# Attention and expert layer on eight cores: value weights by quarters, joins in two parts, and attention rows turned by SyncE's transposing DMA

## The chip, the cores and the metric

The program runs on the 8 cores of one Trainium2 chip. Every core takes one of the 8 batch rows (2048 tokens of 1024 channels) and the cores exchange nothing. The metric is the device time of the slowest core, in microseconds (us).

## The reference

The input is normalised over its channels (`xn`), and two branches that both read `xn` are added to it:

```python
qkv = einsum('bnh,oh->bno', xn, w_qkv) + b_qkv      # q, k, v: 16 heads of 64
q = silu(q); k = softmax(k, axis=tokens)
kv = einsum('bhnd,bhne->bhde', k, v)                # 64 x 64 a head
out = layernorm(einsum('bhnd,bhde->bhne', q, kv)) * ln_g + ln_b
gate = sigmoid((xn @ w_g1.T + b_g1) @ w_g2.T + b_g2)
attn = (out * gate) @ w_out.T + b_out
# experts: 8 of 1024 x 1024, top 2 of a token, at most 769 tokens of an expert
ffn = sum over the two experts of weight * (xn @ We[e])
y = x + attn + ffn
```

## The kernel before, in words

There is no scheduler: each engine has a program of its own (`tensor_program`, `vector_program`, `scalar_program`, `sync_program`, `gpsimd_program`), written out in order, and named semaphores join them. An engine stands at a wait until it is met, and what is behind it in its program waits too. A core goes through these stages:

1. **V stage.** SyncE loads 16 tiles of 128 tokens (`load_x`, 512 KB each). VectorE takes the statistics of a tile, ScalarE normalises it into `qb`, TensorE turns it (eight 128x128 transposes), VectorE copies the turned tile to `xT`, and TensorE makes the value rows in units listed in `V_UNITS`: a tile by one half (512 columns) of the value weights, `big<-wv_t`. `TURN_BEFORE` says ahead of which unit a tile is turned. GpSimd's queue loads the weights and casts them to bf16 on the way.
2. **K stage.** 32 units `u` (eight matmuls of 512 columns): keys, their maximum (VectorE, `nmx`), exponential (ScalarE), transposes, and the products with the value rows. Every fourth unit VectorE joins four partial sums into `kv_sb` (`join_a`, `join_b`). Between these, VectorE runs the routing of tokens to experts in pieces (`next(routing)`); one piece ends in `hbf`, from which TensorE counts places (31 small matmuls) behind unit 23.
3. **Attention stage.** A loop over steps `s` of 0 to 20. TensorE makes two query units a step (`q_unit`, 8 matmuls each) up to s = 15, then the two halves of an expert's first block. From s = 4 on each step takes an attention tile `i = s - 4` (16 tiles): TensorE multiplies queries with `kv_sb` into banks 4 and 5; VectorE takes the statistics (`st2`, `mv2`); GpSimd makes scale and shift (`rs2`); ScalarE writes the normalised rows to `nb[i % 2]`, which frees banks 4 and 5 for the next tile; VectorE multiplies by `g_rep` and adds `b_rep`; TensorE turns `nb` (`turn_z`, eight transposes into bank 6), and VectorE joins it with the gate (`gt`, also turned: channels on partitions) into `xT`. The gate is four matmuls of 128 columns for each half of the channels. GpSimd's queue meanwhile loads the weights of experts 2 to 7 by quarters.
4. **Expert stage.** 39 blocks of 128 gathered tokens through one expert each (line 1073 from the ninth on); results go to DRAM (`eo_d`).
5. **Tail.** Output projection of `xT`, sum with the two gathered expert rows and `x`, store.

The buffer `nb` has two slots. In the kernel before, ScalarE writes tile i there once TensorE has turned tile i - 2 (`tz_pe`).

Of the kernel before, what the change touches and what calls it, by code (L numbers as in the profile page):

```python
# [30 lines left out]
V_UNITS = [(t, 0) for t in range(8)] + [(t, 1) for t in range(8)] + [(t, h) for t in range(8, NT) for h in range(2)]  # L31
TURN_BEFORE = [0, 0, 1, 2, 3, 4, 5, 6, 12, 14] + [16 + 2 * (t - 10) for t in range(10, NT)]
# [13 lines left out]
def build_nc():  # L46
# [23 lines left out]
    with contextlib.ExitStack() as ctx:  # L70
# [87 lines left out]
        at_pe, at_v, at_g, n_v, n_a = sem("at_pe"), sem("at_v"), sem("at_g"), sem("n_v"), sem("n_a")  # L158
        tz_pe, z_v, pp = sem("tz_pe"), sem("z_v"), sem("pp")
# [73 lines left out]
        def sync_program(s):  # L233
# [44 lines left out]
        def gpsimd_program(g):  # L278
            g.iota(jp[:], [[1, 128]], base=0, channel_multiplier=-1,
                   allow_small_or_imprecise_dtypes=True).then_inc(cst_jp, 1)  # L280
            for j in range(2):
                g.dma_start(out=wstrip(2, 0)[:, 4 * j:4 * j + 4, :],
                            in_=cc(wv_t)[:, 4 * j:4 * j + 4, 0:512]).then_inc(ld_wv[j], 16)
# [18 lines left out]
            g.wait_ge(ld_x[5], 16)  # L302
            g.dma_start(out=wstrip(2, 1), in_=cc(wv_t)[:, :, 512:1024]).then_inc(ld_wv[2], 16)
# [45 lines left out]
            for n in range(8, NTILE):  # L349
# [10 lines left out]
                if n == 12:  # L360
                    g.wait_ge(tz_pe, NT)
# [20 lines left out]
        def scalar_program(a):  # L382
# [15 lines left out]
            def v_evict(n):  # L398
                t, h = V_UNITS[n]
                a.wait_ge(v_pe, n + 1)  # L400
                a.activation(vtile(t)[:, 512 * h:512 * (h + 1)], bank(n % 4), AF.Copy).then_inc(v_a, 1)

            for n in range(-3, KU):
# [12 lines left out]
            for u in range(KU + 4):  # L416
                if 2 <= u < KU + 2:
                    exp_turned(u - 2)
                if u < KU:
# [3 lines left out]
                    if u == 0:  # L423
                        a.wait_ge(v_pe, KU)
# [6 lines left out]
                if u == 23:  # L431
# [25 lines left out]
            for s in range(NSTEP):  # L457
# [3 lines left out]
                if i >= 0:  # L461
# [7 lines left out]
                    if i >= 2:  # L469
                        a.wait_ge(tz_pe, i - 1)  # L470
# [29 lines left out]
        def vector_program(v):  # L500
# [241 lines left out]
            def join_b(f, n):  # L742
# [7 lines left out]
                v.tensor_scalar(cb[:, 20:24], cb[:, 8:12], cb[:, 17:18], None, op0=ALU.mult).then_inc(dd, 1)  # L750
                v.wait_ge(kv_pe, 4 * f + 4)
                v.wait_ge(dd, n + 4)
                kb = bank(4 + f % 2)
                v.scalar_tensor_tensor(acc[:, 0, :], kb[:, 0:128], cb[:, 20:21], bv_rep[:, 128 * f:128 * (f + 1)],
                                       op0=ALU.mult, op1=ALU.add).then_inc(dd, 1)
                v.wait_ge(dd, n + 5)
                v.scalar_tensor_tensor(acc[:, 1, :], kb[:, 128:256], cb[:, 21:22], acc[:, 0, :],
                                       op0=ALU.mult, op1=ALU.add).then_inc(dd, 1)
                v.wait_ge(dd, n + 6)
                v.scalar_tensor_tensor(acc[:, 0, :], kb[:, 256:384], cb[:, 22:23], acc[:, 1, :],  # L760
                                       op0=ALU.mult, op1=ALU.add).then_inc(dd, 1)
                v.wait_ge(dd, n + 7)
# [10 lines left out]
            for u in range(KU + 4):  # L773
# [6 lines left out]
                if u >= 7 and u % 4 == 3:  # L780
                    join_b((u - 7) // 4, n)
                    n += 7
# [3 lines left out]
                if 13 <= u < KU and u % 4 != 3:  # L786
                    next(routing, None)

            for s in range(NSTEP + 1):
# [24 lines left out]
                if i >= 1:  # L814
                    v.wait_ge(tz_pe, i)
                    v.wait_ge(ga_a, 2 * i)
                    v.scalar_tensor_tensor(  # L817
                        xT[:, :, 128 * (i - 1):128 * i], gt[:, (i - 1) % 2, :].rearrange("p (c n) -> p c n", c=KC),
                        1.0, bank_t(6).rearrange("p (c n) -> p c n", c=KC),
                        op0=ALU.add, op1=ALU.mult).then_inc(z_v, 1)  # L820
                if 0 <= i < NT:
                    v.wait_ge(n_a, i + 1)
                    v.tensor_tensor(nb[:, i % 2, :], nb[:, i % 2, :], g_rep[:], ALU.mult).then_inc(dd, 1)
# [343 lines left out]
```

## Time and profile before

| | |
|---|---|
| median of 3 runs | 557.46 us (556.47 to 558.16) |
| time of the profiled execution | 558.33 us |
| its span, slowest core (core 7) | 556.6 us |
| spans of the other cores | 551.0 to 555.0 us |
| busy: TensorE, VectorE, ScalarE, GpSimd | 476.9, 251.0, 202.4, 161.3 us |
| queue of GpSimd's DMAs, SyncE's DMAs | 49.9% and 24.0% of the 16 DMA engines' span |

TensorE is busy for 86% of the span, but the rows say what it waits for: a time in them is counted from the start of the core's span; `L` is a line of the kernel before; `PE`, `DVE`, `ACT`, `POOL` and `SP` are TensorE, VectorE, ScalarE, GpSimd and SyncE.

### The profile page before, as it was taken

What the parts mean: (1) busy time and instruction counts of PE and PEld (TensorE: products, weight loads), DVE (VectorE), ACT (ScalarE), POOL (GpSimd) and SP (SyncE); (2) the same over time, 40 slices, a digit from 0 to 9 for tenths busy, and PEclk for the clock granted to TensorE, in tenths of its full rate; (3) what the DMA queues carried; (4) which work ended last, traced back from release to release, by engine and by line L of the source; (5) the groups of instructions that cost most, each with busy time, mean ns of one, the idle gap of its engine ahead of it and who ended that gap; (6) DMA issues with size and microseconds to landing.
All of it is one profiled execution on the core that took longest, in us unless ns stands there. A gap on an engine that the chain in (4) does not pass through costs nothing.

```text
span 556.6 us, 9650 instructions; the slowest of 8 cores (551.0 to 556.6 us)
## 1 busy us (share of the span) xinstructions
PE 476.9 (86%) x2916; PEld 234.7 (42%) x2916; DVE 251.0 (45%) x498; ACT 202.4 (36%) x350; POOL 161.3 (29%) x228
## 2 busy tenths in 40 slices
PE   1489999999897888989888789999999979986994
PEld 1244554445453354445445444444444434432331
DVE  4464631246767665656557611111111101084687
ACT  3265654444454425556545522222222222100000
POOL 3000300007001303334545431142222644363461
PEclk9899999999988889999989999999999998998998
DMA  9799999646996953878897953299435796579997
GB/s 154 228 168 323 244 229 198 183 131 83 154 165 95 142 86 47 111 105 116 114 151 116 203 142 112 95 197 200 132 118 165 203 166 130 165 220 306 339 275 245
DMA packets 43615, 94.00 MB, mean 169 GB/s; under 512 B 6832, under 2 KB 10928, under 8 KB 43568
## 3 DMA queue, kind: packets, MB, share of 16 engines
q0 software_dynamic: 22992, 45.37, 49.9%
q1 hardware_dynamic: 17008, 43.79, 24.0%
q10 hardware_dynamic: 3568, 4.24, 2.3%
q8 instruction: 28, 0.46, 0.4%
q14 instruction: 19, 0.16, 0.1%
HBM read 96.78 MB, written 22.81 MB: 215 GB/s over the span
## 4 chain that ended last, share of the span: by engine, by line
PE 49%; DVE 14%; issue 14%; DMA 12%; ACT 6%; POOL 3%; DVEq 1%; ACTq 0%; SPq 0%; POOLq 0%
PE ps L1073 16%; PE ps L888 9%; PE ps L872 9%; DMA big<-eo_d,sl_i 5%; PE ps L968 3%; ACT qb L454 3%; DMA big<-x_tm 3%; PE ps L984 2%; DMA qb<-xs_d,tok_i 2%; DMA big<-wv_t 2%; ACT nb L472 2%; PE ps L916 1%; DVE xT L817 1%; DVE st L803 1%; PE ps L907 1%
## 5 line engine op out<-in xcount | busy, mean ns | idle before, releaser
L1073 PE MATMUL ps<-wk,xgt 128*128 x496 | 113.3, 382 | 7.2 <-ACT qb L454 5.5
L454 ACT ACTIVATE qb<-ps,wsl 128x512 bf16<-128x512 f32 x78 | 53.6, 688 | 115.5 <-PE ps L1073 99.4
L829 DVE COPY xgt<-pb 128x1024 bf16<-128x1024 bf16 x33 | 22.8, 691 | 129.7 <-PE pb L949 125.8
L1073 PEld LDWEIGHTS ps<-wk,xgt 128*128 128x128 bf16 x496 | 48.5, 98 | 62.5 <-issue 13.8
L1098 PE MATMUL ps<-big,xT 128*128 128x512 bf16 x256 | 60.4, 388 | 4.9 <-DVE big L848 4.9
L872 PE MATMUL ps<-big,xT 128*128 128x512 bf16 x256 | 61.0, 394 | 2.4 <-DMA big<-wv_t 2.3
L888 PE MATMUL ps<-xT,big 128*128 128x512 bf16 x256 | 62.8, 391 | 0.0
L968 PE MATMUL ps<-xT,big 128*128 128x512 bf16 x256 | 60.7, 384 | 0.0
L351 POOL DMA_INDIRECT qb<-xs_d,tok_i x31 | 30.2, 974 | 70.3 <-PE pb L949 68.4
L230 POOL DMA_DIRECT2D wk<-we x64 | 35.4, 591 | 43.9 <-PE ps L888 40.8
L1098 PEld LDWEIGHTS ps<-big,xT 128*128 128x128 bf16 x256 | 23.9, 99 | 36.9 <-issue 12.2
L872 PEld LDWEIGHTS ps<-big,xT 128*128 128x128 bf16 x256 | 25.1, 101 | 31.3 <-issue 6.0
L472 ACT ACTIVATE nb<-ps,rs 128x512 bf16<-128x512 f32 x32 | 23.1, 773 | 41.5 <-POOL rs L335 41.5
L888 PEld LDWEIGHTS ps<-xT,big 128*128 128x128 bf16 x256 | 24.0, 100 | 31.2 <-issue 9.1
L968 PEld LDWEIGHTS ps<-xT,big 128*128 128x128 bf16 x256 | 24.2, 99 | 25.4 <-issue 1.8
L984 PE MATMUL ps<-wk,xgt 128*128 128x512 bf16 x128 | 31.1, 391 | 2.3 <-ACT qb L443 2.3
L949 PE MATMUL pb<-ident_b,qb 128*128 128x128 bf16 x312 | 23.8, 219 | 10.5 <-DMA qb<-xs_d,tok_i 3.2
L776 DVE TENSOR_REDUCE nmx<-ps 128x1 f32<-128x512 f32 x32 | 21.9, 690 | 23.3 <-PE ps L888 21.6
L425 ACT ACTIVATE big<-ps,nmx 128x512 bf16<-128x512 f32 x32 | 22.0, 687 | 27.3 <-DVE nmx L776 27.2
L949 PEld LDWEIGHTS pb<-ident_b,qb 128*128 128x128 bf16 x312 | 18.2, 97 | 26.0 <-issue 25.9
L859 PE MATMUL pb<-ident_b,qb 128*128 128x128 bf16 x128 | 11.4, 241 | 19.3 <-ACT qb L395 19.3
L375 POOL DMA_INDIRECT big<-eo_d,sl_i x16 | 15.3, 958 | 40.2 <-DVE big L839 18.4
(184 smaller groups left out, 581.2 us busy)
## 6 DMA issues: line engine op xcount, KB each, us to landing
big<-x_tm SPq DMA_DIRECT2D x32, 512.0 KB, 10.2
wk<-we POOLq DMA_DIRECT2D x64, 256.0 KB, 10.3
eo_d<-qb SPq DMA_DIRECT2D x39, 256.0 KB
big<-x_fm SPq DMA_DIRECT2D x8, 1024.0 KB, 10.2
xs_d<-qb SPq DMA_DIRECT2D x16, 256.0 KB, 11.5
y<-big SPq DMA_DIRECT2D x16, 256.0 KB
y<-big ACTq DMA_DIRECT2D x16, 256.0 KB
big<-wk_t POOLq DMA_DIRECT2D x2, 1024.0 KB, 29.2
```

Source lines behind the costliest of these rows:

```text
L230: g.dma_start(out=wk8[k][:, 1024 * e:1024 * (e + 1)], in_=we[e][128 * k:128 * (k + 1), :]).then_inc(ld_w[e], 16)
L351: g.indirect_dma_start(out=qb[:, n % 4, :], out_offset=None, in_=xs_d, in_offset=bass.IndirectOffsetOnAxis(ap=tok_i[:, ORDER[n]:ORDER[n] + ...
L454: a.activation(qb[:, 4 + n % 4, 512 * h:512 * (h + 1)], bank(expert_bank(2 * n + h)), AF.Copy, scale=wsl[:, ORDER[n]:ORDER[n] + 1]).then_i ...
L472: m = a.activation(nb[:, i % 2, 512 * h:512 * (h + 1)], bank(4 + h), AF.Identity, bias=rs2[:, i % 2, 3:4], scale=rs2[:, i % 2, 1:2])
L829: v.tensor_copy(xgt[:, m % 2, :], bank_t(6 + m % 2)).then_inc(tg_v, 1)
L872: i = t.matmul(bank(n % 4), xT[:, k, 128 * x:128 * (x + 1)], wstrip(2, h)[:, k, :], start=(k == 0), stop=(k == KC - 1))
L888: i = t.matmul(bank(u % 3), big[:, k, 3072 + 128 * f:3072 + 128 * (f + 1)], xT[:, k, 512 * c:512 * (c + 1)], start=(k == 0), stop=(k == KC ...
L949: i = t.transpose(bank_t(6 if n <= 4 else 6 + n % 2)[:, 128 * k:128 * (k + 1)], qb[:, n % 4, 128 * k:128 * (k + 1)], ident_b[:])
L968: m = t.matmul(bank(n % 3), big[:, k, 7168 + 128 * f:7168 + 128 * (f + 1)], xT[:, k, 512 * c:512 * (c + 1)], start=(k == 0), stop=(k == KC ...
L984: m = t.matmul(bank(expert_bank(2 * n + h)), xgt[:, n % 2, 128 * k:128 * (k + 1)], wk8[k][:, 1024 * b + 512 * h:1024 * b + 512 * (h + 1)], ...
L1073: m = t.matmul(bank(expert_bank(2 * n + h)), xgt[:, n % 2, 128 * k:128 * (k + 1)], wk8[k][:, bass.ds(at, 512)], start=(k == 0), stop=(k == ...
L1098: m = t.matmul(bank((m2 + 4) % 8), xT[:, k, 128 * x:128 * (x + 1)], big[:, k, 512 * h:512 * (h + 1)], start=(k == 0 and x < 8), stop=(k == ...
```

## The change

- Value weights come in three loads: columns 0 to 255, 256 to 511, 512 to 1023. The first eight tiles go through the first quarter, then the second, then the second half. SyncE no longer holds tiles 2 to 7 until the first weights have landed.
- `join_b` is cut in two: its second part, `join_c`, runs one unit later. Routing pieces move from units with `u % 4 != 3` to those with `u % 4 != 0`, and the counting matmuls from behind unit 23 to behind unit 22.
- The gate is made by token: one matmul of 512 columns for each half, tokens on partitions.
- TensorE no longer turns attention rows. VectorE multiplies by `g_rep`, adds `b_rep` and joins the gate in place in `nb`, one step later and behind the statistics of the next tile; then SyncE issues one transposing DMA a tile, `nb` to `xT` (128x1024 bf16, 256 KB). ScalarE writes tile i to `nb` once the transposing DMA of tile i - 2 has landed (`tz_d`).

```diff
-V_UNITS = [(t, 0) for t in range(8)] + [(t, 1) for t in range(8)] + [(t, h) for t in range(8, NT) for h in range(2)]
-TURN_BEFORE = [0, 0, 1, 2, 3, 4, 5, 6, 12, 14] + [16 + 2 * (t - 10) for t in range(10, NT)]
+V_UNITS = ([(t, 0, 256) for t in range(8)] + [(t, 256, 256) for t in range(8)] + [(t, 512, 512) for t in range(8)]
+           + [(t, lo, 512) for t in range(8, NT) for lo in (0, 512)])
+TURN_BEFORE = [0, 0, 1, 2, 3, 4, 5, 6, 20, 22] + [24 + 2 * (t - 10) for t in range(10, NT)]
...
-            load_x(0)
-            load_x(1)
-            s.wait_ge(ld_wv[0], 16)
-            for t in range(2, 8):
+            for t in range(8):
                 load_x(t)
-            s.wait_ge(xn_a, 6)
+            s.wait_ge(xn_a, 8)
...
+            def turn_z(i):
+                s.wait_ge(z_v, i + 1)
+                s.dma_start_transpose(out=xT[:, :, 128 * i:128 * (i + 1)], in_=nb[:, i % 2, :]
+                                      ).then_inc(tz_d[i % 2], 16)
+
+            for i in range(12):
+                turn_z(i)
             for n in range(NTILE):
...
+                if n < 4:
+                    turn_z(12 + n)
...
                     if i >= 2:
-                        a.wait_ge(tz_pe, i - 1)
+                        a.wait_ge(tz_d[i % 2], 16 * (i // 2))
...
-                if 13 <= u < KU and u % 4 != 3:
+                if u >= 8 and u % 4 == 0:
+                    join_c((u - 8) // 4, n)
+                    n += 3
+                if 13 <= u < KU and u % 4 != 0:
                     next(routing, None)
...
-                if i >= 1:
-                    v.wait_ge(tz_pe, i)
-                    v.wait_ge(ga_a, 2 * i)
-                    v.scalar_tensor_tensor(
-                        xT[:, :, 128 * (i - 1):128 * i], gt[:, (i - 1) % 2, :].rearrange("p (c n) -> p c n", c=KC),
-                        1.0, bank_t(6).rearrange("p (c n) -> p c n", c=KC),
-                        op0=ALU.add, op1=ALU.mult).then_inc(z_v, 1)
-                if 0 <= i < NT:
-                    v.wait_ge(n_a, i + 1)
...
+                if i >= 1:
+                    v.wait_ge(dd, n)
+                    v.wait_ge(ga_a, 2 * i)
+                    v.scalar_tensor_tensor(nb[:, (i - 1) % 2, :], gt[:, (i - 1) % 2, :], 1.0,
+                                           nb[:, (i - 1) % 2, :], op0=ALU.add, op1=ALU.mult).then_inc(z_v, 1)
...
-                if u == 23:
+                if u == 22:
                     t.wait_ge(h_v, 1)
...
-                for f in range(4 * h, 4 * h + 4):
-                    m = t.matmul(bank((7, 3)[h])[:, 128 * (f % 4):128 * (f % 4 + 1)], wg2_sb[:, 128 * f:128 * (f + 1)],
-                                 g1_sb[:, (i // 4) % 2, 128 * (i % 4):128 * (i % 4 + 1)], start=True, stop=True)
+                m = t.matmul(bank((7, 3)[h]), g1_sb[:, (i // 4) % 2, 128 * (i % 4):128 * (i % 4 + 1)],
+                             wg2_sb[:, 512 * h:512 * (h + 1)], start=True, stop=True)
...
-                if i >= 1:
-                    turn_z(i - 1)
```

On TensorE, one step of the attention stage and the head of the next stood like this before (`ps<-xT,big` is a query unit, `ps<-kv_sb,qb` the attention tile, `ps<-g_sb,wg_sb` a half of the gate, `pb<-ident_b,nb` the turning of `nb`):

```order
L998 MATMUL ps<-kv_sb,qb 128x128 x8
L957 MATMUL ps<-g_sb,wg_sb 128x128 x4
L968 MATMUL ps<-xT,big 128x512 x8
L1011 MATMUL pb<-ident_b,nb 128x128 x8
L957 MATMUL ps<-g_sb,wg_sb 128x128 x4
L968 MATMUL ps<-xT,big 128x512 x8
L998 MATMUL ps<-kv_sb,qb 128x128 x8
```

The same place in the changed kernel:

```order
L1010 MATMUL ps<-kv_sb,qb 128x128 x8
L969 MATMUL ps<-wg_sb,g_sb 128x512
L980 MATMUL ps<-xT,big 128x512 x8
L969 MATMUL ps<-wg_sb,g_sb 128x512
L980 MATMUL ps<-xT,big 128x512 x8
L1010 MATMUL ps<-kv_sb,qb 128x128 x8
```

The eight transposes are gone and four matmuls of a gate half have become one of 512 columns. On VectorE, one step and the head of the next stood like this before (`st<-ps` and `mv<-st` are the statistics, `xT<-gt,pb` the join with the gate):

```order
L803 BN_STATS st<-ps 128x6
L804 BN_STATS st<-ps 128x6
L809 BN_AGGR mv<-st 128x2
L817 SCALAR_TENSOR_TENSOR xT<-gt,pb 128x8x128
L823 TENSOR_TENSOR nb<-nb,g_rep 128x1024
L826 TENSOR_TENSOR nb<-nb,b_rep 128x1024
L803 BN_STATS st<-ps 128x6
```

In the changed kernel, `nb` in these rows is the tile of the step before:

```order
L821 BN_STATS st<-ps 128x6
L822 BN_STATS st<-ps 128x6
L827 BN_AGGR mv<-st 128x2
L834 TENSOR_TENSOR nb<-nb,g_rep 128x1024
L837 TENSOR_TENSOR nb<-nb,b_rep 128x1024
L842 SCALAR_TENSOR_TENSOR nb<-gt,nb 128x1024
L821 BN_STATS st<-ps 128x6
```

Before, the two `nb` operations ahead of the next statistics worked on the tile that ScalarE had just written. Now they work on the tile written a step earlier, and the join stands behind them.

## Rows read from the trace of the kernel before

**Rows 1.** The page's 40 slices of the span (13.9 us each): DMA share in tenths.
```profile
DMA  9799999646996953878897953299435796579997
```
**Rows 2.** The chain that ended last, core 7: start us, us, what.
```profile
213.92 0.78 ACT nb L472
...
283.80 0.77 ACT nb L472
...
293.77 0.78 ACT nb L472
...
312.78 0.77 ACT nb L472
```
**Rows 3.** Timeline of one attention step: start us, us, operation [idle before <-releaser].
```profile
257.44 1.45 ACT L472 ACTIVATE nb<-ps,rs 128x512 bf16<-128x512 f32 x2 [2.21 <-POOL rs L335]
...
258.98 0.69 DVE L823 TENSOR_TENSOR nb<-nb,g_rep 128x1024 bf16<-128x1024 bf16 x1 [1.00 <-ACT nb L472]
...
259.78 0.69 DVE L826 TENSOR_TENSOR nb<-nb,b_rep 128x1024 bf16<-128x1024 bf16 x1
...
260.39 0.69 DVE L803 BATCH_NORM_STATS2 st<-ps 128x6 f32<-128x512 f32 x1
...
261.85 0.21 DVE L809 BATCH_NORM_AGGREGATE mv<-st 128x2 f32<-128x12 f32 x1 [0.17 <-DVE st L804]
...
262.23 0.23 POOL L331 TENSOR_SCALAR rs<-mv 128x1 f32<-128x1 f32 x1 [3.61 <-DVE mv L809]
...
262.79 1.22 DVE L817 SCALAR_TENSOR_TENSOR xT<-gt,pb 128x1024 bf16<-128x1024 bf16 x1 [0.73 <-PE pb L1011]
...
263.76 1.45 ACT L472 ACTIVATE nb<-ps,rs 128x512 bf16<-128x512 f32 x2 [2.58 <-POOL rs L335]
...
265.35 0.61 PE L998 MATMUL ps<-kv_sb,qb 128*128 128x128 bf16 x8 [0.79 <-ACT nb L472]
```
**Rows 4.** Groups of TensorE's instructions: count | busy us, mean ns | idle before, releaser.
```profile
L957 PE MATMUL ps<-g_sb,wg_sb 65*128 65x128 bf16 x128 | 12.4, 219 | 0.5 <-ACT g_sb L483 0.5
...
L1011 PE MATMUL pb<-ident_b,nb 128*128 128x128 bf16 x128 | 9.8, 219 | 2.6 <-DVE xgt L813 2.5
```
**Rows 5.** DMA queues and issues, 212 to 312 us.
```profile
q0 software_dynamic: 5566, 10.97, 77.6%
...
wk<-we POOLq DMA_DIRECT2D x36, 256.0 KB, 6.7
```
**Rows 6.** SyncE's first two stores of 256 KB, core 2, 300 to 312 us.
```profile
DMA to landing us min/median/max: 7.2/7.6/8.0
```
**Rows 7.** The same two stores, core 0, 296 to 305 us.
```profile
DMA to landing us min/median/max: 5.0/5.2/5.4
```
**Rows 8.** The same kind of store, core 2, 334 to 345 us.
```profile
DMA to landing us min/median/max: 2.0/2.0/2.0
```
**Rows 9.** The page's DMA issues: queue, count, KB each, us to landing.
```profile
xs_d<-qb SPq DMA_DIRECT2D x16, 256.0 KB, 11.5
```
**Rows 10.** The chain that ended last, V stage.
```profile
1.62 9.50 DMA big<-wv_t
11.20 9.14 DMA big<-x_tm
...
79.83 10.37 PE ps L872 x48
```
**Rows 11.** Timeline of VectorE: statistics of tiles 6 and 7.
```profile
33.75 0.68 DVE L528 BATCH_NORM_STATS2 st<-big 128x6 f32<-128x512 f32 x1
...
36.90 0.68 DVE L528 BATCH_NORM_STATS2 st<-big 128x6 f32<-128x512 f32 x1
```
**Rows 12.** Busy time of a stretch; the last three numbers: clock, DMA share, GB/s.
```profile
10.00:20.00 10.00, 5.49 (x24) 2.60 (x24) 1.34 (x5) 1.74 (x3) 0.00 (x0) 1.00 1.01 234
```
**Rows 13.** Timeline of the K stage: unit 22, and the routing's `hbf`.
```profile
148.02 1.89 PE L888 MATMUL ps<-xT,big 128*128 128x512 bf16 x8
...
153.99 0.29 DVE L596 TENSOR_TENSOR hbf<-rf 128x128 bf16<-128x128 f32 x1
```

More of the change, by code:

```diff
@@ L280, in gpsimd_program, with load_wv @@
                    allow_small_or_imprecise_dtypes=True).then_inc(cst_jp, 1)
-            for j in range(2):
-                g.dma_start(out=wstrip(2, 0)[:, 4 * j:4 * j + 4, :],
-                            in_=cc(wv_t)[:, 4 * j:4 * j + 4, 0:512]).then_inc(ld_wv[j], 16)
+            def load_wv(q, lo, hi):
+                g.dma_start(out=big[:, :, 2048 + lo:2048 + hi], in_=cc(wv_t)[:, :, lo:hi]).then_inc(ld_wv[q], 16)
+            load_wv(0, 0, 256)
             g.memset(eps_sb[:], EPS)
@@ L301, in gpsimd_program @@
                         ).then_inc(st_z, 16)
-            g.wait_ge(ld_x[5], 16)
-            g.dma_start(out=wstrip(2, 1), in_=cc(wv_t)[:, :, 512:1024]).then_inc(ld_wv[2], 16)
+            g.wait_ge(ld_x[4], 16)
+            load_wv(1, 256, 512)
+            g.wait_ge(ld_x[7], 16)
+            load_wv(2, 512, 1024)
             g.wait_ge(ld_x[7], 32)
@@ L398, in v_evict @@
             def v_evict(n):
-                t, h = V_UNITS[n]
+                t, lo, width = V_UNITS[n]
                 a.wait_ge(v_pe, n + 1)
-                a.activation(vtile(t)[:, 512 * h:512 * (h + 1)], bank(n % 4), AF.Copy).then_inc(v_a, 1)
-            for n in range(-3, KU):
+                a.activation(vtile(t)[:, lo:lo + width], bank(n % 4, 0, width), AF.Copy).then_inc(v_a, 1)
+            for n in range(-3, VU):
                 for t in range(NT):
@@ L772, in vector_program @@
             v.tensor_tensor(ws[:], ws16[:, 0:E], ws16[:, E:2 * E], ALU.add).then_inc(ws_v, 1)
-            for u in range(KU + 4):
+            for u in range(KU + 5):
                 if u < KU:
@@ L852, in tensor_program @@
             t.wait_ge(cst_v, 1)
-            for n in range(KU):
+            for n in range(VU):
                 for x in [x for x in range(NT) if TURN_BEFORE[x] == n]:
@@ L871, in tensor_program @@
                 for k in range(KC):
-                    i = t.matmul(bank(n % 4), xT[:, k, 128 * x:128 * (x + 1)], wstrip(2, h)[:, k, :],
-                                 start=(k == 0), stop=(k == KC - 1))
+                    i = t.matmul(bank(n % 4, 0, width), xT[:, k, 128 * x:128 * (x + 1)],
+                                 big[:, k, 2048 + lo:2048 + lo + width], start=(k == 0), stop=(k == KC - 1))
                 i.then_inc(v_pe, 1)
             t.wait_ge(wr_v, 1)
-            t.wait_ge(v_a, KU)
+            t.wait_ge(v_a, VU)
             for k in range(KC):
@@ L920, in tensor_program @@
                     i.then_inc(rt_pe, 1)
[L921 removed]
+                if u == 14:
                     t.wait_ge(lg_v, 1)
@@ L941, in turn_rows @@
                     t.wait_ge(e_pe, 2 * (n - 1))
-                if n <= 4:
-                    t.wait_ge(z_v, 10 + n)
+                if 1 <= n <= 4:
+                    t.wait_ge(tg_v, n)
+                if n == 0:
+                    t.wait_ge(route_v, 1)
                 if n == 5:
                     t.wait_ge(ga_a, 2 * NT)
-                if n == 6:
-                    t.wait_ge(z_v, NT)
                 for k in range(KC):
@@ L1000, in attention @@
                 m.then_inc(at_pe, 1)
-            def turn_z(i):
-                t.wait_ge(n_v, i + 1)
-                if i >= 1:
-                    t.wait_ge(z_v, i)
-                else:
-                    t.wait_ge(route_v, 1)
-                if i >= 10:
-                    t.wait_ge(tg_v, min(i - 9, 5))
-                for f in range(KC):
-                    m = t.transpose(bank_t(6)[:, 128 * f:128 * (f + 1)], nb[:, i % 2, 128 * f:128 * (f + 1)],
-                                    ident_b[:])
-                m.then_inc(tz_pe, 1)
             t.wait_ge(ld_wq, 16)
```

46 lines of the change are left out of this document (24 added, 22 removed).

## Prediction

> **What bounds the kernel now.** I read the chain that ended last first, then the timeline of the attention stage on all engines, then the DMA queues. TensorE's busy share says little here, since each stage has its own limit.
>
> In the V stage the chain goes through loads: tiles 2 to 7 are issued only when the first weights have landed, at 11.1 us, and the first of them lands at 20.3 [rows 10]. From then on the tiles go at VectorE's pace, 3.15 us each (36.90 - 33.75) [rows 11], and once tile 7 is turned TensorE is never idle until the V stage ends at 90.2, at 1.73 us a unit (10.37 / 6) [rows 10].
>
> In the attention stage the chain goes from one write of `nb` to the next. From tile 0 to 11 a step takes (283.80 - 213.92) / 11 = 6.35 us; tile 12 takes 9.97, since the first expert's half stands ahead of it; then 6.34 again [rows 2]. The timeline shows what one step is made of [rows 3]: ScalarE writes `nb` (1.45), VectorE starts on it 0.09 later, its two `nb` operations hold it for 1.41, then the statistics of the next tile up to the aggregate's end 1.67, 0.17 to GpSimd, 1.53 to ScalarE's next write. The sum is 6.32. So the cycle closes through VectorE, and not through TensorE's work: TensorE's eight attention matmuls (0.61) fit beside the `nb` operations.
>
> **The change, part by part.** First the stages ahead of attention. Without the hold, the tiles are issued at once, but the DMA engines are already full between 10 and 20 us at 234 GB/s [rows 12]. Eight tiles (4.2 MB) and the first weight quarter (1 MB read) need 5.2 / 0.234 = 22 us, so tile 7 lands at about 24 us, and VectorE's pace from tile 0 (near 5 us) gives its statistics at 5 + 7 * 3.15 + some 1 = 28 us, against 36.9: 9 us sooner. If the quarter of the weights has to share with all eight tiles and lands only near 20 us, TensorE's turning of tile 2 stands behind it, and with the tiles at 3.15 behind that about 4 of the 9 are left. Against this, each of the first seven tiles has now half the value work done before tile 7 is turned: 7 * 0.87 = 6.1 us that comes later, of which 1 or 2 are won back in shorter waits. V ends 4 us sooner to 2 later; I take 3 sooner.
>
> The K stage gives this back. The counting matmuls now stand behind unit 22, but the routing piece that makes `hbf` is still run in VectorE's unit 21: its seventh piece falls there by either rule. Before, `hbf` was ready at 154.3 while unit 22 had started at 148.0 [rows 13]; TensorE finishes that unit and its transposes some 3 us later and would now stand there for about 3 us. The split of the join shortens VectorE's longest burst, but adds nothing to its free time. I set both stages together at 0, with 4 us either way.
>
> Now the attention stage. The gate by token takes away three of every four matmuls: 128 in 12.4 us become 32 of 512 columns at 1.73 / 8 = 0.22 us, 6.9 us. The transposes take 9.8 us with them [rows 4]. TensorE is 15 us less busy, 1 us a step, which by itself buys nothing, as it isn't what the cycle waits for. What does change the cycle is VectorE's order: between the write of `nb` and the next statistics there is now only TensorE: 0.14 to its start, 0.61, and 0.18 back (as the 0.17 from aggregate to GpSimd), so 0.93 in place of 1.50. The step would be 5.75 [rows 3]. In one step of four TensorE also makes a hidden gate unit of 1.73 and sets about 6.1, the mean is 5.84. VectorE's three `nb` operations (0.80, 0.80 and 1.22 for the join, now all in SBUF; the row of the join from PSUM is the nearest) fit in the 4.1 us between aggregate and next statistics.
>
> The price is the new wait. ScalarE may write tile i only when the transposing DMA of tile i - 2 has landed; queued behind it on ScalarE are the next eviction of a query unit and the gate's second half, and TensorE stands for those. Over two steps this cycle is: write 1.45, attention matmuls 0.93, statistics 1.67, the three `nb` operations 2.82, two passes of a semaphore 0.25, and L, the time from issue to landing. So two steps take 7.1 + L. The new wait is hidden up to L = 2 * 5.84 - 7.1 = 4.6 us, and the step is as long as before at L = 2 * 6.35 - 7.1 = 5.6.
>
> The trace has no transposing DMA. The nearest rows are SyncE's stores of the same 256 KB: 2.0 us in a quiet stretch [rows 8], 5.0 to 5.4 on core 0 and 7.2 to 8.0 on core 2 at the end of this very stage [rows 6, 7], and a median of 11.5 between the loads of the V stage [rows 9]. The DMA engines are 77.6% busy with the weight queue in this stage, and weights of 256 KB land in 6.7 us [rows 1, 5]. The transposing DMA is issued about 3 us behind the aggregate; GpSimd, which waits for the same aggregate, has then just issued the weights of the next step, so the two meet each time. Ends: 2.0 and 11.5. I take 7, by the stores in this stage on the slower of the two cores, since the metric is the slowest core and a transposition is hardly quicker than a plain copy. Then a step takes 7.05, 0.70 more, and 15 steps 10.5 us more.
>
> The Trainium skill prices the transposing DMA itself, in "DMA: Bandwidth & Descriptors", Latency and other measured facts, at 261 GB/s; 256 KB would be 1.0 us by it as an estimate, and with a quiet store's 2.0 us added L would be 3.0, the wait hidden and the sum 550. No row here shows such a rate, and those under load argue against taking it for the whole.
>
> Nothing behind the attention stage changes. The profiled execution took 558.3 us (span 556.6 and 1.7 around it), 0.9 above the median: 558.3 + 0 + 10.5 = 568.8, so 568 beside the runs shown.
>
> **The rivals.**
>
> *The DMA is quick (L up to 4.6).* The wait is hidden and 15 steps gain 0.51 each: 7.7 us, 550; with the 4 us of the V stage kept, 546. For it: 2.0 us when quiet, and its target is SBUF, not DRAM. Against it: the stores in this stage. It decides below L = 5.6; between 4.6 and 5.4 the time is 550 to 556.
>
> *No change.* L of 5.4 to 5.8, or a loss there that the V stage pays: 557. The stores of core 0 lie just below.
>
> *The DMA is slow (L above 9).* No row shows into how many packets a transposition is cut; if they are many more than a store's, each has to take its turn with the weights' packets, which fill 77.6% of the engines' time [rows 5]. With L = 11.5 a step takes 9.3 and 15 steps cost 44 us: 602. L = 9 gives 583. What speaks against it is that the weights of a step are soon through, so that later packets have the engines alone. The skill's "VectorE: DVE Perf Modes", The three transpose paths, has 1309 ns for a 128x128 transposition by DMA; eight in turn are an estimate of 10.5 us, which as L would put the kernel near this rival.
>
> *The start turns out bad.* The quarter lands late and K does not repay: +4 on any of these.
>
> **How the numbers follow.** A measurement of this kernel tells changes over about 0.3%, 1.7 us. Chances: L over 5.8 and up to 9, my forecast with 558 to 583 us, 0.48; slow DMA 0.14; no change 0.10; quick DMA 0.28, of which 0.08 lies between 550 and 556. So faster 0.28, same 0.10, slower 0.62. The forecast is 568, its own range 560 to 583. The slow case starts at 583 and the quick one ends at 546; to leave out no more than 0.2 the range goes from 548 to 590.
>
> **What would show it.** In the changed profile: `nb` writes 7 us apart, in pairs of a short and a long step, with ScalarE's idle time before them ended by the DMA `xT<-nb`, and that DMA 6 to 8 us to landing; gate group 7 us, no turning of `nb` in TensorE; tile 7's statistics near 28 to 33 us; the V stage's end near 87; TensorE idle some 3 us before the counting matmuls. I am wrong in the main step if ScalarE's wait still ends with GpSimd's `rs`, or if a step is under 6.35 or over 8; and in the first if K ends 4 us sooner.

## The result, and the profile after

The changed kernel takes 586.8 us (median of 4 runs, 585.1 to 588.8) beside 557.8 us before on the same chip: ratio 1.053, 95% interval 1.049 to 1.057. The prediction was 568 in a range of 548 to 590: the sign was right, the size (+10) a third of the +29 measured. Some executions, whatever the kernel, run some per cent longer with a lower granted clock on one die: the medians in this document are over all executions, the ratios leave those out.

The spans by core now go from 561.3 (core 7) to 584.6 us (core 2); before they lay within 6 us. The page of the slowest, core 2, has the busy time of TensorE as before (476.9) and GpSimd's 19 us higher (161.3), and 17919 more packets:

```profile
PE 477.1 (82%) x2756; PEld 232.7 (40%) x2756; DVE 251.7 (43%) x498; ACT 204.4 (35%) x358; POOL 180.1 (31%) x228
...
DMA packets 61534, 98.17 MB, mean 168 GB/s; under 512 B 23728, under 2 KB 28848, under 8 KB 61488
```

The chain that ended last, core 2 (start us, us, what):

```profile
1.62 21.66 DMA big<-wv_t
...
239.99 10.79 DMA xT<-nb
...
259.00 0.78 ACT nb L485
266.04 0.78 ACT nb L485
273.07 0.77 ACT nb L485
...
325.74 17.31 DMA xT<-nb
```

The first row answers to [rows 10]: the first value weights land at 23.3 us, not 11.1. The `nb` writes answer to [rows 2]: where no DMA is waited for, a step is 7.03 us, not 6.35. And twice the chain goes through a transposing DMA of 10.8 and 17.3 us.

One such step in the timeline of core 2 (start us, us, operation [idle before <-releaser]), against [rows 3]:

```profile
255.05 0.21 DVE L827 BATCH_NORM_AGGREGATE mv<-st 128x2 f32<-128x12 f32 x1 [0.17 <-DVE st L822]
255.18 0.67 DVE L834 TENSOR_TENSOR nb<-nb,g_rep 128x1024 bf16<-128x1024 bf16 x1
...
255.43 0.50 POOL L343 TENSOR_SCALAR rs<-mv 128x1 f32<-128x1 f32 x1 [6.66 <-DVE mv L827]
...
255.95 0.69 DVE L837 TENSOR_TENSOR nb<-nb,b_rep 128x1024 bf16<-128x1024 bf16 x1
256.07 1.00 POOL L345 TENSOR_TENSOR rs<-rs,mhalf 128x1 f32<-128x1 f32 x1
...
256.81 1.23 DVE L842 SCALAR_TENSOR_TENSOR nb<-gt,nb 128x1024 bf16<-128x1024 bf16 x1 [0.17 <-DVE nb L837]
...
257.25 0.92 POOL L347 TENSOR_SCALAR rs<-mv,rs 128x1 f32<-128x1 f32 x1 [0.18 <-POOL rs L345]
...
258.32 1.45 ACT L485 ACTIVATE nb<-ps,rs 128x512 bf16<-128x512 f32 x2 [3.67 <-POOL rs L347]
```

Each of GpSimd's three small operations now runs beside one of VectorE's row operations, and each is longer. From GpSimd's start to ScalarE's write it is 258.32 - 255.43 = 2.89 us, where the kernel before had 1.53. The groups of all 16 tiles say the same (count | busy us, mean ns | idle before, releaser). Before:

```profile
L333 POOL TENSOR_TENSOR rs<-rs,mhalf 128x1 f32<-128x1 f32 x16 | 9.1, 570 | 2.4 <-POOL rs L331 0.2
L335 POOL TENSOR_SCALAR rs<-mv,rs 128x1 f32<-128x1 f32 x16 | 4.2, 261 | 2.8 <-POOL rs L333 2.8
L331 POOL TENSOR_SCALAR rs<-mv 128x1 f32<-128x1 f32 x16 | 3.8, 235 | 69.3 <-DVE mv L809 69.3
```

After:

```profile
L345 POOL TENSOR_TENSOR rs<-rs,mhalf 128x1 f32<-128x1 f32 x16 | 15.8, 988 | 2.4 <-POOL rs L343 0.2
L347 POOL TENSOR_SCALAR rs<-mv,rs 128x1 f32<-128x1 f32 x16 | 11.1, 692 | 2.8 <-POOL rs L345 2.8
...
L343 POOL TENSOR_SCALAR rs<-mv 128x1 f32<-128x1 f32 x16 | 6.4, 400 | 66.7 <-DVE mv L827 66.7
```

What ScalarE waited for ahead of `nb` (us in total, times, longest), and the transposing DMA's time to landing, core 2:

```profile
ACT nb L485 <- POOL rs L347: 40.5, 13, 3.8
...
ACT nb L485 <- DMA xT<-nb: 23.7, 3, 10.9
```
```profile
DMA to landing us min/median/max: 3.1/5.6/17.3
```

Of 16 writes, 13 still wait for GpSimd (3.1 us each) and only 3 for the DMA. Those three last 23.7 us; three waits for GpSimd in their place would have been 9.3, so the DMA adds some 14 us (an estimate). On the other cores the waits for the DMA sum to 13.0 (core 7) to 33.3 us (core 6).

By stage, core 2, after against before: V ends 6.4 us later, the token tables' matmuls start 9.0 later, the first `nb` write 7.3 later, the last one 32.3 later, so 25.0 in the loop (124.6 us against 99.6). The core ends 32.4 later; before, core 7 was the slowest, so that the two spans are 28.0 apart. Over the cores the loop takes from 110.4 us (core 7) to 126.5 (core 6).

### The profile page after: what moved, and what is told of

Its sections match the earlier page's. It is cut to its first block, busy times and chain, and to the rows that moved or that the text cites. A ratio compares the mean times of both kernels' runs of the same rounds, so it can differ in the third digit from the quotient of the medians.

```text
span 584.6 us, 9349 instructions; the slowest of 8 cores (561.3 to 584.6 us)
## 1 busy us (share of the span) xinstructions
PE 477.1 (82%) x2756; PEld 232.7 (40%) x2756; DVE 251.7 (43%) x498; ACT 204.4 (35%) x358; POOL 180.1 (31%) x228
## 2 busy tenths in 40 slices
DMA packets 61534, 98.17 MB, mean 168 GB/s; under 512 B 23728, under 2 KB 28848, under 8 KB 61488
## 4 chain that ended last, share of the span: by engine, by line
PE 46%; DMA 16%; DVE 14%; issue 11%; ACT 7%; POOL 5%; DVEq 1%; ACTq 0%; POOLq 0%; SPq 0%
PE ps L1070 19%; PE ps L885 9%; DMA big<-eo_d,sl_i 7%; PE ps L901 5%; DMA xT<-nb 5%; DMA big<-wv_t 4%; ACT qb L467 4%; PE ps L996 3%; PE ps L980 2%; ACT nb L485 2%; PE ps L1010 2%; POOL rs L345 2%; PE ps L929 1%; DVE st L821 1%; POOL big L388 1%
## 5 line engine op out<-in xcount | busy, mean ns | idle before, releaser
L1070 PE MATMUL ps<-wk,xgt 128*128 x496 | 111.9, 379 | 7.0 <-ACT qb L467 5.6
L885 PE MATMUL ps<-big,xT 128*128 128x512 bf16 (+1 forms) x320 | 60.1, 345 | 9.4 <-DMA big<-wv_t 9.2
L980 PE MATMUL ps<-xT,big 128*128 128x512 bf16 x256 | 65.7, 407 | 0.0
L1096 PE MATMUL ps<-big,xT 128*128 128x512 bf16 x256 | 60.2, 388 | 2.6 <-DVE big L865 2.6
L901 PE MATMUL ps<-xT,big 128*128 128x512 bf16 x256 | 62.1, 388 | 0.0
L885 PEld LDWEIGHTS ps<-big,xT 128*128 128x128 bf16 x320 | 31.6, 101 | 32.6 <-issue 9.9
L980 PEld LDWEIGHTS ps<-xT,big 128*128 128x128 bf16 x256 | 26.6, 105 | 32.9 <-issue 8.9
L1096 PEld LDWEIGHTS ps<-big,xT 128*128 128x128 bf16 x256 | 24.0, 99 | 34.5 <-issue 9.5
L996 PE MATMUL ps<-wk,xgt 128*128 128x512 bf16 x128 | 34.1, 419 | 3.8 <-ACT qb L456 3.5
L962 PE MATMUL pb<-ident_b,qb 128*128 128x128 bf16 x312 | 25.0, 226 | 14.8 <-ACT gt L500 9.8
L901 PEld LDWEIGHTS ps<-xT,big 128*128 128x128 bf16 x256 | 23.9, 100 | 30.9 <-issue 8.6
L821 DVE BATCH_NORM_STATS2 st<-ps 128x6 f32<-128x512 f32 x16 | 11.2, 699 | 48.5 <-PE ps L1010 48.5
L1010 PE MATMUL ps<-kv_sb,qb 128*128 128x128 bf16 x128 | 11.2, 239 | 25.0 <-ACT nb L485 20.3
```

The lines of the kernel that those rows point to most:

```text
L885: i = t.matmul(bank(n % 4, 0, width), xT[:, k, 128 * x:128 * (x + 1)], big[:, k, 2048 + lo:2048 + lo + width], start=(k == 0), stop=(k == ...
L901: i = t.matmul(bank(u % 3), big[:, k, 3072 + 128 * f:3072 + 128 * (f + 1)], xT[:, k, 512 * c:512 * (c + 1)], start=(k == 0), stop=(k == KC ...
L962: i = t.transpose(bank_t(6 if n <= 4 else 6 + n % 2)[:, 128 * k:128 * (k + 1)], qb[:, n % 4, 128 * k:128 * (k + 1)], ident_b[:])
L980: m = t.matmul(bank(n % 3), big[:, k, 7168 + 128 * f:7168 + 128 * (f + 1)], xT[:, k, 512 * c:512 * (c + 1)], start=(k == 0), stop=(k == KC ...
L996: m = t.matmul(bank(expert_bank(2 * n + h)), xgt[:, n % 2, 128 * k:128 * (k + 1)], wk8[k][:, 1024 * b + 512 * h:1024 * b + 512 * (h + 1)], ...
L1010: m = t.matmul(bank(4 + f // 4)[:, 128 * (f % 4):128 * (f % 4 + 1)], qb[:, blk, 128 * f:128 * (f + 1)], kv_sb[:, f, :], start=True, stop=True)
```

## Experiments

All ratios are against the kernel before on the same chip, with their 95% interval; "loop" is the time from the first to the last `nb` write of a core. Of runs e1 to e4 the parent is the changed kernel.

**e1: a third slot for `nb`.** `bv_rep` is free in this stage, and every third tile goes there.

```diff
-                    if i >= 2:
-                        a.wait_ge(tz_d[i % 2], 16 * (i // 2))
+                    if i >= 3:
+                        a.wait_ge(tz_d[i % 3], 16 * (i // 3))
```

> The changed kernel with a third slot for the normalised rows (the buffer of the value bias, dead by then), so that ScalarE waits for the transposing DMA of tile i - 3 in place of i - 2. Two theories. Theory DMA (the late landing of the transposing DMA is what lengthens the attention stage): ScalarE's wait for that DMA all but goes and a step falls to my 5.84 us, the stage loses some 20 us, time near 566. Theory POOL (GpSimd's three small operations of a step take 2.4 us in place of 1.1 because VectorE now works on the rows in SBUF beside them): a step without any DMA wait is already 7.03 us in the changed kernel and stays there; only the 24 to 33 us of ScalarE's wait for the DMA on the slow cores go in part, time near 572 to 576.

585.0 us, ratio 1.053 (1.048 to 1.059): no gain on the slowest core, where both theories had expected one. Cores 1, 2, 5, 6 and 7 have no wait for the DMA left, and their loops still take 107 to 110 us against 99.6 before: a step of 7.04 on core 5. Cores 0, 3 and 4 had DMAs of over 20 us, waits of 14 to 25 us, and loops of 121 to 123. So two causes stand in the loop: one in the steps of every core, as long as TensorE makes query units (the last steps take 6.24 us here, and took 6.34 before), and a DMA that is late now and then, by more than a slot's time.

**e2: VectorE's row operations held until GpSimd has made the scale.**

```diff
                 if 1 <= i:
                     v.wait_ge(n_a, i)
+                    v.wait_ge(at_g, min(i + 1, NT))
```

> The changed kernel with one wait more: VectorE starts on its three row operations only when GpSimd has made the scale and shift of the next tile. Theory POOL: GpSimd's operations return to 0.23, 0.57 and 0.26 us, a step without a DMA wait falls from 7.03 to about 6.2 us (the row operations, 2.8 us, now just overlap the write and the matmuls, 2.5 us), but the rows are ready 1.5 us later, so more of the transposing DMA shows; time 575 to 583. Theory DMA alone: GpSimd's times don't matter, the rows are later and the DMA wait longer, time 590 to 600.

591.8 us, ratio 1.069 (1.060 to 1.077). GpSimd's operations went back to the nanosecond, so it was the row operations beside them that slowed them. The groups of this run:

```profile
L345 POOL TENSOR_TENSOR rs<-rs,mhalf 128x1 f32<-128x1 f32 x16 | 9.1, 570 | 2.4 <-POOL rs L343 0.2
L347 POOL TENSOR_SCALAR rs<-mv,rs 128x1 f32<-128x1 f32 x16 | 4.2, 261 | 2.8 <-POOL rs L345 2.8
...
L343 POOL TENSOR_SCALAR rs<-mv 128x1 f32<-128x1 f32 x16 | 3.8, 235 | 93.5 <-DVE mv L827 93.5
```

But the time rose. The join ends later, so the DMA is issued later, while ScalarE would be ready a microsecond sooner; with two slots the wait takes the gain and more. On core 2, the slowest:

```profile
ACT nb L485 <- DMA xT<-nb: 54.0, 10, 12.0
```

**e3: SyncE's hold of tiles 2 to 7 put back.**

```diff
-            for t in range(8):
+            load_x(0)
+            load_x(1)
+            s.wait_ge(ld_wv[0], 16)
+            for t in range(2, 8):
                 load_x(t)
```

> The changed kernel with SyncE's hold back: tiles 2 to 7 are issued only when the first quarter of the value weights has landed. If the quarter landed at 23 us because it shared the DMA engines with eight tiles, it lands near 8 to 10 us now, the V stage's first unit starts near 13 and the V stage ends some 4 to 8 us sooner than 95; time 579 to 583. If the quarter is slow by its own small pieces (1 KB read, 512 B written), it lands near 16 us or later and nothing is gained, or the tiles come later and the stage ends later.

577.0 us, ratio 1.036 (1.030 to 1.041). The first quarter lands at 12.5 us (1.62 + 10.85) on core 2 in place of 23.3, and V ends at 88.7 to 92.7 us over the cores in place of 95.3 to 97.5. In the V stage the hold is worth 3 to 8 us, by core. The ratio fell by more, 0.017 or some 9 us; where the rest comes from was not traced.

**e4: weights of experts 2 to 6 asked for only at step 16** (one execution), to see the transposing DMA without the weight queue beside it.

```diff
-                for e, j in W_QUARTERS[5 * s // 4:5 * (s + 1) // 4] if s < 16 else [(7, s - 16)]:
+                for e, j in [] if s < 16 else W_QUARTERS + [(7, 0)] if s == 16 else [(7, s - 16)]:
```

> The changed kernel with the weights of experts 2 to 6 loaded only at step 16, so that the transposing DMAs of tiles 0 to 10 have the engines nearly alone. It shows L by itself: near 3 us (2.3 us of engine time and latency) if the load beside it makes the 5.6 to 17; unchanged at 5 to 6 if that is its own time. GpSimd's three operations stay slow (2.4 us a step) by theory POOL, since no load has to do with it; theory that descriptor making for the weights slows GpSimd: they return to 1.1 us. The time itself gets worse, as weights are late for the experts.

The total, 623 us, is the price of the late weights. The DMA, on the slowest core (core 3):

```profile
DMA to landing us min/median/max: 3.0/3.7/26.6
```

The median is 3.7 or 3.8 us on every core against 5.6 to 7.1 with the weights beside it, and the 26.6 came when all the weights were asked for at once. GpSimd's operations still took 403, 924 and 692 ns: the weight queue is not what slows them. And the first eleven steps of the loop, with no wait for the DMA in them, took 7.2 to 7.4 us on average over the cores, where the kernel before has 6.35: this price stands with a quick DMA too.

**e5: the kernel before with the new attention stage alone, and e6: with the new V and K stages alone.** Each takes its hunks of the change and leaves the others.

> The kernel before with the attention stage of the changed kernel alone (gate by token, order of VectorE, transposing DMA); V and K stages as before. Theory (the stages add up): the attention stage alone costs what its loop got longer on core 2, 124.6 - 99.6 = 25 us, less about 1.7 in the token tables ahead of it and 3 in the expert stage: 578 us (572 to 584), ratio 1.036. The three operations of GpSimd are 400, 990 and 690 ns here too, steps without a DMA wait 7.0 to 7.2 us. Rival (the late start is hidden, since the attention stage waits for other things anyway): it has the whole loss, 587. Rival (the collision and the waits depend on the start of the changed kernel, by where the weight queue stands): under 570.

> The kernel before with quarters of the value weights, no hold of tiles, joins in two parts and counting matmuls one unit earlier; attention stage as before. Theory (the stages add up): the token tables end 8 us later than in the kernel before, as in the changed one, and nothing behind it changes: 566 us (564 to 569), ratio 1.015; V ends near 95 to 97 and K goes back 0 to 2. Rival (the late start is hidden): 558, within 0.3% of before.

e5: 583.5 us, ratio 1.044 (1.040 to 1.048). e6: 563.1 us, 1.0095 (1.007 to 1.012). Of 557.8 that is 24.6 and 5.3, together 29.9; measured for both at once: 29.0. The totals add up, the parts less well: the loops of e5 take 117.4 to 133.3 us, those of the changed kernel 110.4 to 126.5. The slowest core of e5 waited more for the DMA than any of the changed kernel:

```profile
ACT nb L483 <- DMA xT<-nb: 45.2, 7, 13.0
...
ACT nb L483 <- POOL rs L345: 28.2, 9, 4.0
```

And e3, with the same attention stage behind the changed V and K stages and the hold, has 1.036 and loops of 111.9 to 127.5, though its V stage ends no sooner than that of e5 (88.7 to 92.7 beside 87.6 to 90.7). The two intervals just touch, so this is a hint and no more that what the DMA waits cost depends on the stages ahead of the loop.

**e7: third slot, hold, and row operations held back, together; e10: the same without the last.**

> The changed kernel with three things at once: a third slot for attention rows, the hold of tiles 2 to 7, and VectorE's row operations held until GpSimd has made the scale. Theory (two causes in the loop: GpSimd slowed by VectorE, and DMA waits): GpSimd's operations are 235, 570 and 261 ns, a step without a DMA wait is 6.1 to 6.3 us, the loop of a core without DMA waits 95 to 99 us. Start +3.5, tables -1.7, expert stage -3, loop -2: 555 us where no DMA wait is left; with the 12 to 14 us of waits that the worst cores had with three slots, 568. Range 553 to 570. Rival (one cause, the DMA): the step stays 7.0 without a DMA wait and the time is over 574. Rival (holding VectorE back makes every transposing DMA later, and three slots do not cover it): DMA waits on all cores over 15 us, 575 or more.

> The changed kernel with a third slot for attention rows and the hold of tiles 2 to 7, VectorE's row operations not held back: the run with all three (562.6 us, loop 96.2 us on the cores without DMA waits) less the one edit on VectorE. Theory (GpSimd slowed by VectorE is a cause of its own, worth 0.9 us a step): GpSimd's operations are 400, 990 and 690 ns again, the step is 7.0, the loop of a core without DMA waits 107 to 110 us, the time 572 (568 to 577). Rival (the hold and the slots do it, GpSimd's pace is hidden): 560 to 565.

e7: 562.6 us, ratio 1.007 (1.004 to 1.009). e10: 573.3 us, 1.031 (1.026 to 1.037). The `nb` writes of core 5, which waits for no DMA in either, first in e7, then in e10:

```profile
243.87 1.45 ACT L491 ACTIVATE bv_rep<-ps,rs 128x512 bf16<-128x512 f32 x2 [2.56 <-POOL rs L353]
...
249.99 1.45 ACT L491 ACTIVATE nb<-ps,rs 128x512 bf16<-128x512 f32 x2 [2.55 <-POOL rs L353]
...
256.13 1.45 ACT L491 ACTIVATE nb<-ps,rs 128x512 bf16<-128x512 f32 x2 [2.02 <-POOL rs L353]
```
```profile
245.84 1.45 ACT L491 ACTIVATE nb<-ps,rs 128x512 bf16<-128x512 f32 x2 [3.67 <-POOL rs L353]
...
252.88 1.45 ACT L491 ACTIVATE bv_rep<-ps,rs 128x512 bf16<-128x512 f32 x2 [3.46 <-POOL rs L353]
...
259.92 1.45 ACT L491 ACTIVATE nb<-ps,rs 128x512 bf16<-128x512 f32 x2 [3.46 <-POOL rs L353]
```

6.13 us a step against 7.04, and loops of 95.9 and 110.3: one edit on VectorE, a single wait, is worth 14 us of the loop where the DMA is covered. In e10 seven cores had no wait for the DMA at all, and the eighth one of 2.8 us. In e7 the steps were quicker and so covered less of the same DMAs: core 5 was through in 542.0 us, core 4, with 29.7 us of waits, in 564.0. So between the two profiled executions the slowest core gained only 6.7 us (570.7 to 564.0); between the ratios it is 0.025, again some 14 us.

**e8: no DMA, but the order the change was after.** Base is the kernel before. VectorE runs statistics of tile i, the join of tile i - 2 from PSUM, and then, once GpSimd has the scale, the row operations of tile i - 1; TensorE turns a tile a step later; the gate has three slots. **e9** is e8 with VectorE's copy of gathered rows (steps 15 to 20) ahead of the row operations.

```diff
-                if i >= 1:
-                    v.wait_ge(tz_pe, i)
...
-                if 0 <= i < NT:
-                    v.wait_ge(n_a, i + 1)
+                if i >= 2:
+                    join_gate(i - 2)
+                if i >= 1:
+                    v.wait_ge(n_a, i)
+                    v.wait_ge(at_g, min(i + 1, NT))
```

> The kernel before with TensorE's turning and the gate by channel kept, and only the order of the attention step changed: VectorE runs the statistics of tile i, the join of tile i-2 from PSUM, and, once GpSimd has made the scale of tile i, the two row operations of tile i-1; TensorE turns a tile one step later; the gate has three slots. Theory (the cycle of nb writes closes through what VectorE does ahead of the statistics, and GpSimd keeps its pace beside a join that reads PSUM): GpSimd's operations stay 235, 570, 261 ns, TensorE's own work (two query units 3.46, attention 0.61, gate 0.8, turning 0.6, a fourth of a hidden unit 0.43: 5.9) and the cycle of 5.75 give a step of 5.9 to 6.1 in place of 6.35: 4 to 7 us less, 552 us (550 to 555). Rival (TensorE is the bound, its order now has stalls): step 6.35 or more, 557 to 560.

> The kernel of the previous run (turning a step later) with one thing moved: in the steps with an expert's half, VectorE copies the gathered rows ahead of the two row operations and not behind them. There the last five steps took 9.9 to 10.1 us each with TensorE idle about 2 us before each half, and then at half clock, against 6.3 in the kernel before; the steps ahead of them took 5.6 to 6.8, mean 6.1. Theory (only the place of that copy was bad): the last five steps come to 6.2 to 6.6 but for the first (10), the loop from 107 to 91 to 94 us, and the time to 549 to 554. Rival (the five steps are slow because TensorE now waits for the join ahead of the gathered rows, whatever the copy does): the loop stays over 103 and the time over 564.

e8: 570.3 us, ratio 1.023 (1.020 to 1.025); both of its theories missed. The first eleven steps were as expected (6.08 on average, GpSimd's operations at 235, 570 and 261 ns), but the last four took 9.9 to 10.1 on core 6, the slowest, and 8.2 to 10.6 over the cores, where the kernel before has 9.97 in the first of them and 6.34 in the other three. TensorE in two of those halves, core 6:

```profile
281.74 3.44 PE L994 MATMUL ps<-wk,xgt 128*128 128x512 bf16 x8 [1.96 <-DVE xgt L834]
...
286.14 1.89 PE L994 MATMUL ps<-wk,xgt 128*128 128x512 bf16 x7
```

It waits 1.96 us for the copied rows, and then the same eight matmuls take 3.44 us, at the lower of the clock's two levels (granted clock 0.54 in this stretch, so 1.2 GHz), where the next half (one of its records is missing) took 1.89 at a granted clock of 1.00. So a wait of 1.96 us costs 3.5 here. e9 took the copy forward: 562.4 us, 1.009 (1.006 to 1.012). Its last three steps take 6.9 to 8.7, and the first of the later expert blocks (line 1085) starts 26.2 to 27.8 us behind the loop, where before it was 20.9 to 21.1. That lies between what its two theories gave: the copy's place was more than half of e8's loss (0.023 to 0.009), and in the steps with an expert's half the order costs time in both places of the copy that were tried.

**e11: the K stage's part of the change alone.**

> The kernel before with the K stage's part of the change alone: joins in two parts, routing pieces moved, counting matmuls behind unit 22 and the transposes of the router behind unit 14. Theory (the K stage of the run with the start alone was 2 to 3 us longer by itself, which comes from the counting matmuls' wait, and the tables' matmuls then go at full clock and give 1.7 back): K 90 to 91 us in place of 88, tables to first nb write 7.9 in place of 9.5, time within 1.5 us of before, 558 to 559.5. Rival (K was longer there only because V ended later): K 88 us and 556 to 558.

556.35 us beside 555.69, ratio 1.002 (0.999 to 1.004): no difference that can be told. K (ScalarE's part of it) takes 90.4 to 91.5 us in place of 87.2 to 88.4, and the tables' matmuls, at full clock here on every core (32 in 2.3 us, before 4.0 on most cores), give 1.6 back.

**e12: the order of e8 for tiles 0 to 10, that of the kernel before from step 16 on.** In step 15 VectorE and TensorE catch up by one tile, ahead of the long step that stands there anyway (9.97 us, [rows 2]).

```diff
+                if 1 <= i <= 11:
+                    if i >= 2:
+                        join_gate(i - 2)
+                    v.wait_ge(at_g, i + 1)
+                    n = scale_rows(i - 1, n)
...
+                if s == 15:
+                    join_gate(10)
+                    n = scale_rows(11, n)
+                if s >= 16:
+                    join_gate(i - 1)
```

> The kernel before with the order of the two last experiments for tiles 0 to 10 only: join of tile i-2, row operations of tile i-1 once GpSimd has the scale, TensorE's turning a step later; from the first step with an expert's half on everything stands as in the kernel before, and the one tile that is over is caught up with in the 3 to 4 us that TensorE waits there anyway. Theory: eleven steps of 6.08 in place of 6.35 (3.0 us less), the last ones 6.34 as before, first expert line as long after the loop as before (21 us), so 553 beside a before of 556 to 558: ratio 0.994 to 0.997. Rival (the catching up is not covered): within 0.3% of before.

552.8 us beside 555.4, ratio 0.995 (0.992 to 0.997): 0.5% faster than the kernel before, and the only version here that is. The `nb` writes, core 5:

```profile
267.33 1.45 ACT L476 ACTIVATE nb<-ps,rs 128x512 bf16<-128x512 f32 x2 [2.00 <-POOL rs L338]
273.01 1.45 ACT L476 ACTIVATE nb<-ps,rs 128x512 bf16<-128x512 f32 x2 [2.07 <-POOL rs L338]
279.77 1.45 ACT L476 ACTIVATE nb<-ps,rs 128x512 bf16<-128x512 f32 x2 [2.08 <-POOL rs L338]
```

5.68 where TensorE has nothing extra, 6.76 in the step with the gate's hidden unit, loops of 95.7 to 97.1 us. The cycle of 5.75 that the prediction had worked out for statistics first is there (5.68), once GpSimd is left alone.

**e13: the attention stage of e5 with e7's slots and row operations held back, on the start of the kernel before.**

> The kernel before with the attention stage of the changed kernel, a third slot for attention rows, and VectorE's row operations held until GpSimd has made the scale; the start of the kernel before. Theory (start, collision and DMA waits add up, and the collision and most waits are gone here): steps without a DMA wait 6.14, cores without one are through the loop in 96 us and are 3 to 5 us faster than before; the slowest core still has 10 to 20 us of DMA waits: 559 us (554 to 565), against 562.6 with the start of the changed kernel. Rival (with the start of before the loop meets the weights at a worse time): 568 or more.

562.8 us, ratio 1.015 (1.011 to 1.018). Against e5 that is 16 us less, which is what slots and holding back are worth together. The 559 expected missed by 4: beside e7's 1.007 the start of the kernel before did not show as a gain but as a loss, of 0.008 in the ratio with intervals apart. That is the direction of e5 beside e3, and the reason stays open.

## Why the prediction was wrong, step by step

**The step that failed is the attention cycle, in the sentence that took the rest of the cycle over from the kernel before ("The step would be 5.75").** The prediction itself had named the sign of it: ScalarE's wait that still ends with GpSimd's `rs`, as 13 of 16 do. The change moves VectorE's row operations to where GpSimd makes the scale, and the prediction priced GpSimd's part at the 1.53 of [rows 3] all the same. In that row the operation beside GpSimd is the join from PSUM; after the change it is three that have both inputs in SBUF, and GpSimd's part is 2.89. The rest of the step (258.32 to 265.36) was right: write 1.45, 0.14 + 0.71 for TensorE, 1.68 for the statistics, 0.17, with 2.89 the 7.04 seen. By e10, where DMA waits are all but gone, this makes the loop 110.3 us, 10.7 more than before in place of the 7.7 less that the quick case had. e7 beside e10 shows it for a cause by taking it away; e2 restores GpSimd's pace by that edit alone, and e4 shows that the weight queue has no part in it.

That the prediction's step of 7.05 and its 10.5 us for the loop lie next to the 7.04 and the 10.7 of this cause is luck. Its 7.05 was a mean over pairs of a short and a long step with a DMA wait in each pair; the 7.04 has no DMA wait in it.

The Trainium skill has the rule, in "SBUF — State Buffer", Who interferes with whom: VectorE's second SBUF input and GpSimd's reads go through one shared interface, and whoever comes second waits. The trace agrees: each of the three operations of GpSimd starts beside a row operation and ends just behind it, by 0.08 (255.93 to 255.85), 0.43 (257.07 to 256.64) and 0.13 us (258.17 to 258.04). The prediction did not draw on it.

**The term for L was mis-sized, in kind more than in size.** The prediction put one L of 7 into every step and got +10.5. With a step of 7.04, two steps cover L up to 2 * 7.04 - 7.1 = 7.0, by its own formula, so a DMA of the median 5.6 to 7.1 costs next to nothing. What costs is the spread: 3.1 to 17.3 on one core. The waits take the loop from e10's 110.3 to 124.6 on core 2 and 126.5 on core 6, 14 to 16 us on the slowest cores. On core 7 they add nothing that can be seen (110.4): its three waits for the DMA, 13.0 us, are hardly longer than waits for GpSimd. That the weight queue makes L longer is shown by e4 at the median. Why single DMAs take over 15 us is not shown. That their 1056 small packets each take turns with the weights' is only argued, from the counts.

**The V stage failed too.** It was to end 3 us sooner and ended 6.4 later. The branch that the prediction named, TensorE's turning of tile 2 behind the late quarter, is what happened, but the quarter landed at 23.3 and not near 20, since it shared the DMA engines with eight tiles: with the hold back (e3) it landed at 12.5. VectorE's statistics on core 2, tiles 3, 4 and 7:

```profile
15.52 0.68 DVE L541 BATCH_NORM_STATS2 st<-big 128x6 f32<-128x512 f32 x1
...
26.84 0.69 DVE L541 BATCH_NORM_STATS2 st<-big 128x6 f32<-128x512 f32 x1
...
36.28 0.68 DVE L541 BATCH_NORM_STATS2 st<-big 128x6 f32<-128x512 f32 x1
```

A gap of 11 us stands behind tile 3, and tile 7 is at 36.3, where it was before (36.9 on core 7 [rows 11], 35.6 on core 2). Nothing was gained, and the 6.1 us of value work that the prediction had put behind tile 7 is about the 6.4 seen.

**The K stage's wait was right in place and nearly in size (about 3 us forecast)**. It came on top of V's loss; there was no gain of V for it to take back. The counting matmuls on core 2, in their order with the units around them:

```profile
153.55 1.89 PE L901 MATMUL ps<-xT,big 128*128 128x512 bf16 x8
...
159.89 0.26 PE L941 MATMUL ps<-hbf,ltri_b 128*128 128x128 bf16 x1 [2.30 <-DVE hbf L609]
...
161.25 3.57 PE L901 MATMUL ps<-xT,big 128*128 128x512 bf16 x8
```

2.30 us of waiting for `hbf`, and then a unit at the lower clock (granted 0.50), 3.57 against 1.89. The slow unit is not new: the kernel before had one at the same place (core 7, at 152.78: 3.49 us) behind a wait of 2.19 for ScalarE. New is the wait for `hbf`, and K is 2 to 3 us longer (e11). Both stages together were to be 0, 4 either way: e6 has +5.3.

**TensorE's saving was priced too high and was of no matter.** A gate half of one matmul was to be 0.22 us, since 1.73 / 8 is what a unit's matmul takes in a row of eight; alone it takes 0.38 at full clock and 0.63 at the lower one (32 in 13.7 us, more than the 12.4 of [rows 4]). Only the turning's 9.8 us left, and TensorE's busy time did not fall, since others took longer, part of them at the lower clock behind waits: the query units 65.7 us in place of 60.5, the experts' first halves 34.1 in place of 31.2 (core 2).

**The rivals.** The slow DMA's L of 11.5 was reached by single DMAs, and by no core's median in the changed kernel. The quick DMA's L of up to 4.6 was the median only without the weights beside it (3.7 to 3.8 in e4), and there the steps were still 7.04 and more, as GpSimd was slow all the same. The Trainium skill's 1309 ns a block ("VectorE: DVE Perf Modes", The three transpose paths) gave an estimate of 10.5 us, and its 261 GB/s ("DMA: Bandwidth & Descriptors", Latency and other measured facts) one of 3.0. The traces agree with the second for a DMA without the weights beside it (3.0 at the least, 3.7 at the median), and with neither for the median beside them.

## What to carry to other kernels

When an operation is moved in an engine's order, look at what runs beside it in its new place, on VectorE and GpSimd above all: here operations with both inputs in SBUF cost GpSimd's tiny ones 0.2 to 0.4 us each, and on a cycle that closes through GpSimd this is paid in each step where they meet. A transfer put on such a cycle is priced by its longest times on the slowest core, not its median, and making the rest of the cycle faster takes its cover away. What the new order is worth is best tried without the new transfer: here only such a version (e12) beat the kernel before.

## What the runs showed of the hardware

- A transposing DMA of 128x1024 bf16 from SBUF to SBUF: 3.0 us at the least, 3.7 at the median without a weight queue beside it, 5.6 to 7.1 with it, the longest on a core 6.8 to 17.4 in the changed kernel, up to 23.4 in e1, and 25 to 28 in e4, where all the weights were asked for at once. It goes out as small packets: 16896 more under 512 B than before for 16 of them (after 23728, before 6832), 1056 each. SyncE is held 1.23 us by each issue.
- GpSimd's operations on one element a partition: 235, 570 and 261 ns alone or beside an operation of VectorE that reads PSUM, 400, 988 and 692 beside ones with two SBUF inputs (means of the 16 tiles; core 2 of the changed kernel, core 7 of the one before).
- TensorE, after a wait of 2.0 to 2.3 us for another engine, ran its next eight matmuls of 512 columns in 3.4 to 3.6 us in place of 1.9, at a granted clock of 0.50 to 0.54: in e8, and in the K stage of both kernels.
